# Global attention with its operands built on the chip, in one phase, instead of through DRAM in two

## The chip, the cores and the metric

One Trainium2 chip, all 8 of its cores. Each core runs the same program on its own data; nothing is exchanged between cores. The metric is the device time of the slowest core, in microseconds, from the start to the end of one execution.

## The reference

The input is x of shape 4 x 1024 x 128. Three blocks follow each other, each with a layer norm ahead: a feed-forward block (itself two layers of local attention and a gated MLP), a global attention, and the feed-forward block again.

```python
x = x + 0.5 * ffn(layernorm(x))
x = x + attn(layernorm(x))
x = x + 0.5 * ffn(layernorm(x))

# attn: 16 heads of 8 channels over all 1024 tokens, weights binarised
q, k, v = (split_heads(binlinear(x, W, b)) for W, b in ((Wq, bq), (Wk, bk), (Wv, bv)))
att = softmax(einsum('bhtd,bhsd->bhts', q, k) * 8 ** -0.5)
y = einsum('bhts,bhsd->bhtd', att, v)
return binlinear(y, Wp, bp)
```

The change concerns the attention `attn` alone. Its softmax needs for each query row the maximum over 1,024 keys, and its scores need more than bf16 precision.

## The kernel before

Two cores share a batch element. Each runs the first feed-forward over all 1,024 tokens (phase f0), computes the global attention for its own 640 query tokens (`TQ`, five tiles of 128) against all 1,024 keys, and runs the last feed-forward over its 640 tokens (f1). Phases are separated by a barrier of all engines. Within a phase each engine has its own instruction stream, written by hand, and semaphores order them. Each engine takes its instructions strictly in order.

**Operands.** A head has 8 channels. To get precision from bf16 matmuls, q and k are split into three bf16 parts each, and all nine products of parts are stacked along the contraction: 9 x 8 = 72 rows (`KROWS`). Row 72 holds ones in K and minus the row maximum in Q, so that the matmul itself subtracts the maximum; the rest of the 128 rows is ones in K and zeros in Q. `project_phase` computes q, k and v, splits them on ScalarE, VectorE and GpSimd, stores the parts to DRAM buffers (`scratch_k`, `scratch_q`) and loads them back in the stacked order, with each part repeated, by `load_keys` and `load_queries`. The heads 0 to 3 come first, the other twelve after them, all on SP's queue.

**The loop.** `attention_phase` goes over four groups of four heads (`QUADS`), in each over two chunks of queries (`CHUNKS`: 256 and 384 columns), in each over eight key tiles: 64 steps. Step g on TensorE:

- scores, two heads at a time, keys as stationary operand, into one of two slots of two PSUM banks (L1580); ScalarE takes the exponential of both heads at once (L1628);
- a share of the fills of a ring of three PSUM banks. A fill is the score block of one head, 128 queries x 512 keys, queries stationary (L1562), of which VectorE takes the maximum (L1646); or the turning of finished maxima into rows (`rows`, L1567); or the turning of a finished output (`out`, L1572);
- the products of the step before: probabilities times values in fp32, four heads in four column groups of the array, accumulated in one bank O over the eight key tiles (L1590).

`RingPlan` sets the order of fills: maxima run ahead of the scores that need them, 24 (`LEAD`) before the first step. When all maxima of a chunk are there, VectorE combines the two halves (L1667), TensorE turns them, VectorE copies them as rows (L1650), and SP moves them by one DMA into row 72 of Q (L1693). The first scores of a chunk wait for that DMA (`rows_in`). After eight key tiles ScalarE evicts O (L1620), TensorE turns it, VectorE divides by the sum (L1655, L1658).

Ahead of all this, `EarlyNorm` runs the attention's layer norm for the first 768 tokens and the turning of the binarised weights inside f0; VectorE copies the turned weights into `att_w` (L409, L411), which a wait of TensorE's queue (`w_ready`) needs.

## Time and profile before

| | us |
|---|---|
| median of 3 runs | 575.59 |
| lowest and highest | 575.11, 577.61 |
| the profiled execution, its own time | 574.13 |
| its span on the slowest core (core 2) | 571.7 |
| spans of the 8 cores | 566.7 to 571.7 |
| TensorE busy in the span | 451.4 (79%) |
| VectorE busy | 397.1 (69%) |
| ScalarE busy | 348.1 (61%) |
| GpSimd busy | 177.0 (31%) |

All positions in time are microseconds from the start of the span of core 2. f0 ends at about 220, the attention with its output projection at about 420, f1 fills the rest. A busy share is an average over the whole span. In a row of the timeline, "x4" are four instructions drawn as one piece; a bracket at the end tells how long the engine had been idle before it, and what ended that. The start to start distance of pieces on one engine is what a stream of them costs, and it can be less than their durations, which overlap. "f32" stands in these rows for fp32r operands too; the split weights and activations (`wqkv_high`, `w_low`, `f_hn_high`) are fp32r, whose matmuls take one pass, where fp32 takes several.

### The profile page before, as it was taken

Reading aid. Unit: us, or ns where it says so; the run is one execution under the profiler, and the core shown is the slowest. Engines: PE = TensorE matmul, PEld = TensorE weight load, DVE = VectorE, ACT = ScalarE, POOL = GpSimd, SP = SyncE. Lnnn points to the kernel's source line nnn. Section 1 sums busy time; section 2 is a strip of 40 time slices with the busy share of each in tenths; the row PEclk is TensorE's granted clock in tenths of the full one; section 3 lists DMA queues with packets and bytes.
Section 4 is the critical chain, followed back from the end, with each engine's and each line's share of the span. In section 5 each row is a group of like instructions: output and inputs, shape, how many; then the busy total and the mean of one; then the engine's idle time right before and its main releaser. Section 6 shows DMA issues by size and latency. Waiting matters only on the chain. (4 is left out here: it accounts for less than half of the span.)

```text
span 571.7 us, 10892 instructions; the slowest of 8 cores (566.7 to 571.7 us)
## 1 busy us (share of the span) xinstructions
PE 451.4 (79%) x4252; PEld 286.3 (50%) x4267; DVE 397.1 (69%) x602; ACT 348.1 (61%) x570; POOL 177.0 (31%) x130
## 2 busy tenths in 40 slices
PE   4588999999998876080099999999867988888875
PEld 1466777777776654010033333333235676667664
DVE  1777989888888747591089888883048588758852
ACT  4357878777787675200056667677645587676764
POOL 2177956666556103300000000000005465145400
PEclk9689999999999999665589999999967899998997
DMA  8610010011000000311100000000001110000000
GB/s 225 191 38 20 22 38 10 21 29 29 19 19 21 10 2 18 121 69 77 72 1 2 2 2 1 1 1 2 0 14 25 23 26 20 19 19 20 15 2 18
DMA packets 8176, 18.14 MB, mean 32 GB/s; under 512 B 1294, under 2 KB 2830, under 8 KB 7910
## 3 DMA queue, kind: packets, MB, share of 16 engines
q1 hardware_dynamic: 8126, 17.45, 10.6%
...
q14 instruction: 16, 0.13, 0.1%
...
## 5 line engine op out<-in xcount | busy, mean ns | idle before, releaser
L1628 ACT ACTIVATE att_probs<-psum 128x512 f32<-128x512 f32 (+1 forms) x128 | 83.1, 702 | 90.8 <-PE psum L1580 90.7
L1646 DVE TENSOR_REDUCE att_neg_half<-psum 128x1 f32<-128x512 f32 x160 | 102.5, 686 | 43.5 <-PE psum L1562 37.1
L669 POOL TENSOR_TENSOR f_h_low<-xs,f_h_high 64x256 fp32r<-64x256 f32 x16 | 11.2, 700 | 211.4 <-ACT f_h_high L928 210.9
L1580 PE MATMUL psum<-Q,K 128*128 128x256 bf16 (+1 forms) x256 | 47.4, 305 | 28.8 <-DMA Q<-att_m_rows 27.9
L687 POOL TENSOR_TENSOR f_rot<-f_rot 128x1024 f32<-128x1024 f32 x24 | 57.0, 2376 | 34.7 <-DVE f_rot L1083 34.1
L1562 PE MATMUL psum<-K,Q 128*128 128x512 bf16 x145 | 53.0, 420 | 15.8 <-DMA Q<-q_parts 14.2
L697 POOL TENSOR_TENSOR f_rot<-f_rot,f_rnorm 128x512 f32<-128x512 f32 x48 | 51.5, 1094 | 25.6 <-ACT f_rnorm L956 23.7
L679 POOL TENSOR_TENSOR f_rot<-f_rot,f_inverse 128x1024 f32<-128x1024 f32 x21 | 39.8, 1897 | 39.6 <-DVE f_inverse L1114 39.6
L1580 PEld LDWEIGHTS psum<-Q,K 128*128 128x128 bf16 x256 | 22.5, 99 | 52.9 <-issue 30.5
L1590 PE MATMUL psum<-att_probs,vq 128*9 128x256 f32 (+1 forms) x512 | 46.9, 439 | 0.5 <-ACT att_probs L1628 0.5
L1562 PEld LDWEIGHTS psum<-K,Q 128*128 128x128 bf16 x160 | 15.9, 100 | 47.4 <-DVE att_neg_half L1646 25.5
L716 PE MATMUL psum<-wqkv_high,f_h_high 128*128 128x512 f32 x68 | 33.6, 494 | 7.5 <-DVE f_rot L1083 4.9
L765 PE MATMUL psum<-ident,f_rot 128*128 128x128 f32 x208 | 32.9, 297 | 6.9 <-POOL f_rot L697 6.3
L1076 DVE TENSOR_TENSOR f_rot<-psum,tab 128x1024 f32<-128x1024 f32 x26 | 31.3, 1204 | 9.3 <-ACT f_sq L934 9.2
L974 ACT ACTIVATE f_probsT<-psum 128x1024 f32<-128x1024 f32 x26 | 26.6, 1022 | 17.4 <-PE psum L794 17.4
L1109 DVE TENSOR_REDUCE f_total<-f_rot 128x8 f32<-128x1024 f32 x26 | 31.6, 1216 | 7.8 <-ACT f_rot L968 7.7
L963 ACT ACTIVATE f_qkT<-psum 128x1024 f32<-128x1024 f32 x26 | 26.7, 1027 | 12.7 <-PE psum L765 12.6
L853 PE MATMUL psum<-f_hn_high,w_high 128*114 128x256 f32 (+1 forms) x84 | 26.5, 315 | 9.9 <-DVE f_hn L1136 4.3
L1098 DVE TENSOR_REDUCE f_neg_max<-psum 128x8 f32<-128x1024 f32 x26 | 31.6, 1217 | 3.2 <-PE psum L787 2.8
L1083 DVE TENSOR_TENSOR f_rot<-psum,tab 128x512 f32<-128x512 f32 x52 | 33.2, 681 | 0.0
L1146 DVE SCALAR_TENSOR_TENSOR f_u<-psum,b_all,f_u 114x256 f32<-114x256 f32 (+1 forms) x42 | 19.3, 463 | 19.8 <-ACT f_u L1008 17.8
L765 PEld LDWEIGHTS psum<-ident,f_rot 128*128 128x128 f32 x208 | 25.1, 151 | 14.6 <-POOL f_rot L697 10.2
...
## 6 DMA issues: line engine op xcount, KB each, us to landing
f_v_mix<-f_v_cur SPq DMA_DIRECT2D x48, 128.0 KB, 2.3
...
```

What stands on the lines that cost most here:

```text
L679: ops.tensor_tensor(probs, probs, inverse[:, n.s % 2, :].unsqueeze(2).broadcast_to([P, FH, P]), ALU.mult).then_inc(p_ready, 1)
L687: ops.tensor_tensor(rot[n.s % 4][:, :], rot[n.s % 4][:, :], rot2[n.s % 2][:, :], ALU.add).then_inc(add_done, 1)
L697: ops.tensor_tensor(qk, qk, rnorm[:, n.s % 2, i * FH:(i + 1) * FH].unsqueeze(2).broadcast_to([P, FH, FD]), ALU.mult).then_inc(done, 1)
L716: nc.tensor.matmul(out, high, w_high, start=True, stop=False)
L765: last = nc.tensor.transpose(pair(n)[:, i // 4, (i % 4) * P:(i % 4 + 1) * P], rot[n.s % 4][:, i * P:(i + 1) * P], m.ident[:, :])
L1083: last = nc.vector.tensor_tensor(dst[:, :, :, 32 * i:32 * i + 32], qk[:, :, :, 32 - 32 * i:64 - 32 * i], two[:, :, :, 32 * i:32 * i + 32], ...
L1098: nc.vector.tensor_reduce(most, scores, AX.X, ALU.max, negate=True).then_inc(max_ready, 1)
L1562: last = nc.tensor.matmul(bank[:, :], Q[qc][:, head(j, h), at], K[:, head(j, h), kc * 512:(kc + 1) * 512], start=True, stop=True)
L1580: last = nc.tensor.matmul(e_slot(e)[:, h % 2, 0:columns(qc)], K[:, head(j, h), kt * P:(kt + 1) * P], Q[qc][:, head(j, h), :], start=True, ...
L1590: last = nc.tensor.matmul(O[32 * h:32 * h + DH + 1, 0:columns(qc)], vq[:, kt, head(j, h), :], probs[:, g % 2, h, 0:columns(qc)], start=kt ...
L1628: nc.scalar.activation(probs[:, g % 2, 2 * e:2 * e + 2, 0:columns(qc)], e_slot(e)[:, :, 0:columns(qc)], ACT.Exp, scale=float(DH) ** -0.5). ...
L1646: last = nc.vector.tensor_reduce(neg_half[:, j, row, kc:kc + 1], bank[:, :], AX.X, ALU.max, negate=True)
```

## The change

`project_phase`, `load_keys`, `load_queries`, the DRAM buffers and `RingPlan` are gone; there is one phase from the norm to the last output.

- **Operands.** Each of q and k is split into two fp32r parts, a high and a low one. A head has four slots of eight rows: high x high, low x high, high x low, and one with the row of ones and the row of maxima; so 32 rows a head and four heads in 128 rows. `w_rows` holds the weights with each head's columns repeated for the slots, so that one fp32 projection of a quad writes all 128 rows. `k_stack[j]` is 128 x 1024 for four heads. `q_stack` has a block of 640 columns for each head, in which only that head's 32 rows are not zero, so that the same key stack serves all four heads. ScalarE rounds to the high part (`take_high`), VectorE computes the masked rest (L1566), and their sum, rounded again, is the stack: one add for keys, four adds of 32 partitions for queries (`finish_stack`). For the first quad VectorE does these, for the others GpSimd.
- **The ring** has two slots of two banks. A fill is now a head's 128 queries x 1024 keys in two matmuls, and one reduction of VectorE takes the maximum of it; there is nothing to combine. Stacks and values go through the ring as well.
- **Scores** go by single heads through three banks. A step of the 256-column chunk covers two key tiles, so there are 48 steps; an exponential is 384 or 512 columns wide, 192 of them. The order on TensorE in a step is: three heads' scores, half of the fills, the products of the step before, the fourth head's scores, the other fills.
- **Rows** of maxima go by four DMAs, one for each head, 512 bytes a query tile.
- **Order.** The first quad takes its narrow chunk first. `AttentionPlan` spreads the fills by the cost of a step, but forces a job's maxima and three more fills ahead of the job's first step.
- The query tokens' residual XQ is chosen on GpSimd; in f0 the copy of turned weights becomes two copies of 384 elements, and GpSimd clears the fourth slot.

```diff
-            self.nc.vector.tensor_copy(m.att_w[:, 0:2, :].rearrange("p i (d h) -> p i d h", d=DH),
-                                       m.bank[1][:, 0:2 * P].rearrange("p (i h d) -> p i d h", i=2, d=DH))
+            dve.wait_ge(self.late_weights.qkv_low, 3)
+            for i in range(2):
+                self.nc.vector.tensor_copy(m.w_rows[:, i, :, 0:PRODUCTS, :],
+                                           m.bank[1][:, i * P:(i + 1) * P].rearrange("p (h d) -> p h d", d=DH)
+                                           .unsqueeze(2).broadcast_to([P, H, PRODUCTS, DH]))
...
+            for first, count in ((NARROW, WIDE) if j == 0 else (WIDE, NARROW)):
+                self.jobs.append(Job(len(self.jobs), j, first, count))
+
+        ring = [("stack", 0, 1), ("stack", 0, 0)]
+        for job in self.jobs:
+            ring += [("max", job.n, qt, h) for qt in range(job.first, job.first + job.count) for h in range(4)]
+            ring.append(("rows", job.n))
+        for job in self.jobs[:-1]:
+            at = ring.index(("rows", job.n))
+            ring.insert(at + ROWS_AFTER, ring.pop(at))
+        ring.insert(ring.index(("rows", 0)) + 1, ("values",))
+        for j in range(1, QUADS):
+            firsts = [i for i, use in enumerate(ring) if use[0] == "max" and self.jobs[use[1]].quad == j]
+            for i in (0, 1):
+                ring.insert(firsts[0] - STACK_AHEAD, ("stack", j, i))
+
+        self.steps = [(job, kt) for job in self.jobs for kt in range(0, NT, job.keys)]
+        self.first_step = {job.n: next(i for i, (other, _) in enumerate(self.steps) if other is job) for job in self.jobs}
+        last_start = self.first_step[len(self.jobs) - 1] - 2
+        weights = [job.cost for job, _ in self.steps[:last_start]]
+        taken = ring.index(("rows", 0)) + 1 + GAP
+        self.before, self.fills = ring[:taken], []
+        for s, (job, kt) in enumerate(self.steps):
+            needed = ring.index(("rows", job.n)) + 1 + GAP
+            if s < last_start and kt == 0 and taken < needed:
+                self.fills[-1] += ring[taken:needed]
+                taken = needed
+            share = round((len(ring) - taken) * weights[s] / sum(weights[s:])) if s < last_start else 0
+            self.fills.append(ring[taken:taken + share])
+            taken += share
+        assert taken == len(ring)
+        for job in self.jobs[:-1]:
+            self.fills[self.first_step[job.n + 1] + 1].append(("out", job.n))
+        self.after = [("out", len(self.jobs) - 1)]
...
+        def finish_stack(engine, ops, n, done):
+
+            _, j, i = plan.stacks[n]
+            engine.wait_ge(ring_freed, plan.number[plan.stacks[n]] + 1)
+            if i:
+                ops.tensor_tensor(k_stack[j][:, :], high[:, n % 2, :].bitcast(FP32), rest[:, n % 2, :], ALU.add).then_inc(done, 1)
+                return
+            engine.wait_ge(q_clear, j % 2 + 1)
+            if j >= 2:
+                engine.wait_ge(e_filled, 4 * plan.steps_by(j - 2))
+            for h in range(4):
+                rows = slice(32 * h, 32 * h + 32)
+                engine.wait_ge(done, stack_count(n - 1) + h)
+                ops.tensor_tensor(q_stack[j % 2][rows, h, :], high[rows, n % 2, 0:TQ].bitcast(FP32), rest[rows, n % 2, 0:TQ],
+                                  ALU.add).then_inc(done, 1)
...
+            def scores(s, h):
+                job, kt = steps[s]
+                u = 4 * s + h
+                if u >= E_BANKS:
+                    pe.wait_ge(e_done, u - E_BANKS + 1)
+                for i in range(job.keys):
+                    last = nc.tensor.matmul(e_bank(u)[:, i * job.columns:(i + 1) * job.columns],
+                                            k_stack[job.quad][:, (kt + i) * P:(kt + i + 1) * P],
+                                            q_stack[job.quad % 2][:, h, job.tokens], start=True, stop=True)
...
+            for s, (job, kt) in enumerate(steps):
+                if kt == 0:
+                    pe.wait_ge(rows_in, 64 * (job.n + 1))
+                uses = plan.fills[s]
+                half = len(uses) // 2
+                for h in range(3):
+                    scores(s, h)
+                for use in uses[:half]:
                     fill(use)
+                if s:
+                    products(s - 1)
+                scores(s, 3)
+                for use in uses[half:]:
                     fill(use)
+            products(len(steps) - 1)
             for use in plan.after:
                 fill(use)
...
+            def take_high(use):
+                n, k = plan.stacks.index(use), plan.number[use]
+                _, j, i = use
+                act.wait_ge(ring_filled, k + 1)
+                if n >= 2:
+                    wait_stacked(act, n - 2)
+                nc.scalar.activation(high[:, n % 2, 0:width[i]], ring(k)[:, 0:width[i]], ACT.Identity, scale=m.sign[:, i:i + 1],
+                                     bias=signed_bias[:, i * QUADS + j:i * QUADS + j + 1]).then_inc(high_ready, 1)
...
+                elif use[0] == "stack":
+                    n = plan.stacks.index(use)
+                    _, j, i = use
+                    dve.wait_ge(high_ready, n + 1)
+                    if n >= 2:
+                        wait_stacked(dve, n - 2)
+                    last = nc.vector.tensor_scalar(rest[:, n % 2, 0:width[i]], bank[:, 0:width[i]],
+                                                   m.row_bias[:, i * QUADS + j:i * QUADS + j + 1], m.low[:, i:i + 1],
+                                                   ALU.add, ALU.mult)
...
+            for i in range(2):
+                at = slice(i * QUADS, (i + 1) * QUADS)
+                last = nc.gpsimd.tensor_scalar(signed_bias[:, at], m.row_bias[:, at], m.sign[:, i:i + 1], None, ALU.mult)
+            last.then_inc(bias_signed, 1)
+            for i in range(2):
+                nc.gpsimd.memset(q_stack[i][:, :, :].rearrange("p h t -> p (h t)").bitcast(FP32), 0.0).then_inc(q_clear, 1)
+            nc.gpsimd.memset(vq[:, :, :, DH:], 1.0).then_inc(ones_in, 1)
+            pool.wait_ge(stacked_first, 2)
+            nc.gpsimd.tensor_scalar(chosen_part[:, 0, :], m.X[:, 0:TQ], m.sel[:, 0:1], None, ALU.mult)
+            nc.gpsimd.tensor_scalar(chosen_part[:, 1, :], m.X[:, T - TQ:T], m.sel[:, 1:2], None, ALU.mult).then_inc(split_x, 1)
+            pool.wait_ge(split_x, 1)
+            nc.gpsimd.tensor_tensor(XQ[:, :], chosen_part[:, 0, :], chosen_part[:, 1, :], ALU.add).then_inc(chosen_x, 1)
+            for n in range(2, len(plan.stacks)):
...
+            for job in jobs:
+                sp.wait_ge(ring_freed, plan.number[("rows", job.n)] + 1)
+                for h in range(4):
+                    row = 32 * h + MAX_ROW
+                    sp.dma_start(q_stack[job.quad % 2][row:row + 1, h, job.tokens].rearrange("a (t q) -> a t q", q=P).bitcast(FP32),
+                                 m_rows[h * job.count:(h + 1) * job.count, job.n, :].bitcast(FP32)).then_inc(rows_in, 16)
```

VectorE at the start of the attention, before, from the norm's scaling on (`prj_rest` and `prj_parts_k` belong to the bf16 splits):

```order
L237 TENSOR_TENSOR normed<-psum,ln1b_rstd 128x256
L1349 TENSOR_SCALAR prj_first_part<-normed,small 128x640
L1351 SCALAR_TENSOR_TENSOR prj_normed_q<-normed,small,prj_first_part 128x640
L1360 SCALAR_TENSOR_TENSOR prj_rest<-psum,small,prj_parts_k 128x512
L1363 CAST prj_parts_k<-prj_rest 128x512
L1297 TENSOR_TENSOR prj_parts_k<-prj_rest,prj_parts_k 128x512
```

and after (`att_rest` is the masked rest of a stack, `att_high` the rounded part, L1559 the maxima):

```order
L248 TENSOR_TENSOR normed<-psum,ln1b_rstd 128x256
L1590 TENSOR_SCALAR att_chosen_part<-normed,small 128x640
L1592 SCALAR_TENSOR_TENSOR att_normed_q<-normed,small,att_chosen_part 128x640
L1594 MEMSET psum 128x512
L1566 TENSOR_SCALAR att_rest<-psum,small 128x1024
L1409 TENSOR_TENSOR att_k_stack<-att_high,att_rest 128x1024
L1566 TENSOR_SCALAR att_rest<-psum,small 128x640
L1417 TENSOR_TENSOR att_q_stack<-att_high,att_rest 32x640 x4
L1559 TENSOR_REDUCE att_neg_max<-psum 128x1 x9
L1575 CAST att_m_rows<-psum 8x128
L1570 TENSOR_TENSOR vq<-psum,small 128x128x8
```

The splits, the residual's choice and the combining of halves have left VectorE's queue; five sums into the first stacks have come in ahead of the first maximum.

TensorE before, two 384-column steps of the loop (L1580 scores, L1562 fills of the ring, L1590 products):

```order
L1580 MATMUL psum<-Q,K 128x384 x4
L1562 MATMUL psum<-K,Q 128x512 x2
L1590 MATMUL psum<-att_probs,vq 9x384 x4
L1562 MATMUL psum<-K,Q 128x512
L1580 MATMUL psum<-Q,K 128x384 x4
L1562 MATMUL psum<-K,Q 128x512 x2
L1590 MATMUL psum<-att_probs,vq 9x384 x4
```

and after, the end of the fourth step, step 3, which has ten fills (L1466 scores, L1440 maxima, L1478 products, L1452 turned maxima; a step of 256 columns has two key tiles, so eight score matmuls):

```order
L1466 MATMUL psum<-att_q_stack,att_k_stack 128x256 x2
L1440 MATMUL psum<-att_k_stack,att_q_stack 128x512 x2
L1466 MATMUL psum<-att_q_stack,att_k_stack 128x256 x6
L1440 MATMUL psum<-att_k_stack,att_q_stack 128x512 x10
L1478 MATMUL psum<-att_probs,vq 9x256 x8
L1466 MATMUL psum<-att_q_stack,att_k_stack 128x256 x2
L1440 MATMUL psum<-att_k_stack,att_q_stack 128x512 x2
L1452 MATMUL psum<-ident,att_neg_max 12x128
L1440 MATMUL psum<-att_k_stack,att_q_stack 128x512 x6
L1466 MATMUL psum<-att_q_stack,att_k_stack 128x384 x3
L1440 MATMUL psum<-att_k_stack,att_q_stack 128x512 x2
```

Four scores in a row have become three and, behind fills and products, one; five of the fills of step 3 stand ahead of the products of step 2, and the rest ahead of the first scores of 384 columns.

TensorE after, the two steps into which the stacks of the third quad fall (L1426 projects into the ring):

```order
L1440 MATMUL psum<-att_k_stack,att_q_stack 128x512 x2
L1478 MATMUL psum<-att_probs,vq 9x384 x4
L1466 MATMUL psum<-att_q_stack,att_k_stack 128x384
L1426 MATMUL psum<-normed,spare 128x512 x2
L1466 MATMUL psum<-att_q_stack,att_k_stack 128x384 x3
L1426 MATMUL psum<-att_normed_q,spare 128x512
L1426 MATMUL psum<-att_normed_q,spare 128x128
L1478 MATMUL psum<-att_probs,vq 9x384 x4
L1466 MATMUL psum<-att_q_stack,att_k_stack 128x384
L1452 MATMUL psum<-ident,att_neg_max 12x128
```

The key projection stands behind the last scores of its step and the query projection ahead of the next products.

## Rows read from the trace of the kernel before

**Rows 1.** Windows: us of busy time (instructions) by engine, then clock, DMA share, GB/s.

```profile
265.00:280.00 15.00, 0.00 (x0) 0.00 (x0) 0.00 (x0) 0.00 (x0) 0.00 (x0) 0.50 0.19 79
```

**Rows 2.** Waits, 220 to 286: us in total, times, longest.

```profile
PE psum L1580 <- DMA Q<-att_m_rows: 27.9, 1, 27.9
PE psum L1562 <- DMA Q<-q_parts: 14.2, 1, 14.2
```

**Rows 3.** Timeline, first scores: start, length, engine, line.

```profile
285.52 1.01 PE L1580 MATMUL psum<-Q,K 128*128 128x256 bf16 x4 [27.87 <-DMA Q<-att_m_rows]
```

**Rows 4.** Timeline, last division.

```profile
411.31 0.26 DVE L1658 TENSOR_TENSOR Y<-psum,att_rden 128x96 f32<-128x96 f32 x1
```

**Rows 5.** Timeline, one step of 384 columns.

```profile
342.53 0.81 PE L1580 MATMUL psum<-Q,K 128*128 128x384 bf16 x4 [0.16 <-ACT att_probs L1628]
343.06 1.51 ACT L1628 ACTIVATE att_probs<-psum 128x768 f32<-128x768 f32 x2 [0.66 <-PE psum L1580]
343.18 0.59 PE L1562 MATMUL psum<-K,Q 128*128 128x512 bf16 x2
343.60 1.99 DVE L1646 TENSOR_REDUCE att_neg_half<-psum 128x1 f32<-128x512 f32 x3 [0.17 <-PE psum L1562]
343.71 0.83 PE L1590 MATMUL psum<-att_probs,vq 128*9 128x384 f32 x8
344.47 0.39 PE L1562 MATMUL psum<-K,Q 128*128 128x512 bf16 x1
344.70 0.81 PE L1580 MATMUL psum<-Q,K 128*128 128x384 bf16 x4
```

**Rows 6.** Timeline, one step of 256 columns.

```profile
330.08 0.61 PE L1580 MATMUL psum<-Q,K 128*128 128x256 bf16 x4
330.51 1.08 ACT L1628 ACTIVATE att_probs<-psum 128x512 f32<-128x512 f32 x2 [0.44 <-PE psum L1580]
330.53 0.59 PE L1562 MATMUL psum<-K,Q 128*128 128x512 bf16 x2
...
331.05 0.62 PE L1590 MATMUL psum<-att_probs,vq 128*9 128x256 f32 x8
331.60 0.61 PE L1580 MATMUL psum<-Q,K 128*128 128x256 bf16 x4
```

**Rows 7.** Timeline, start of the project phase.

```profile
224.78 1.13 PE L1305 MATMUL psum<-normed,att_w 128*128 128x512 f32 x2 [1.03 <-DVE normed L237]
...
226.09 0.89 DVE L1351 SCALAR_TENSOR_TENSOR prj_normed_q<-normed,small,prj_first_part 128x640 f32<-128x640 f32 x1
```

**Rows 8.** Timeline of PE in f0: fp32r matmuls of 256 and 512 columns.

```profile
67.16 0.28 PE L856 MATMUL psum<-f_hn_low,w_high 128*114 128x256 f32 x1
67.28 0.40 PE L716 MATMUL psum<-wqkv_high,f_h_high 128*128 128x512 f32 x1
67.52 0.40 PE L717 MATMUL psum<-wqkv_low,f_h_high 128*128 128x512 f32 x1
```

**Rows 9.** The page, costliest groups: busy us, mean ns of one, idle before.

```profile
L697 POOL TENSOR_TENSOR f_rot<-f_rot,f_rnorm 128x512 f32<-128x512 f32 x48 | 51.5, 1094 | 25.6 <-ACT f_rnorm L956 23.7
...
L679 POOL TENSOR_TENSOR f_rot<-f_rot,f_inverse 128x1024 f32<-128x1024 f32 x21 | 39.8, 1897 | 39.6 <-DVE f_inverse L1114 39.6
...
L1098 DVE TENSOR_REDUCE f_neg_max<-psum 128x8 f32<-128x1024 f32 x26 | 31.6, 1217 | 3.2 <-PE psum L787 2.8
```

**Rows 10.** The page, DMA issues: KB each, us to landing.

```profile
f_v_mix<-f_v_cur SPq DMA_DIRECT2D x48, 128.0 KB, 2.3
```

**Rows 11.** Line L1693, issues on SP: ns shortest, median, longest.

```profile
L1693 SPq DMA_DIRECT2D Q<-att_m_rows x8: 643/718/739, 254.4 to 390.7; - x8
```

**Rows 12.** Windows of one us, as in rows 1.

```profile
289.00:290.00 1.00, 1.00 (x10) 0.13 (x8) 0.87 (x2) 0.36 (x1) 0.00 (x0) 0.50 0.00 0
...
291.00:292.00 1.00, 0.95 (x9) 0.44 (x12) 0.98 (x2) 0.76 (x2) 0.00 (x0) 1.00 0.00 0
```

**Rows 13.** Timeline, the copy of turned weights in f0.

```profile
203.22 0.41 DVE L409 COPY att_w<-psum 128x256 f32<-128x256 f32 x1
```

494 lines of the change are left out of this document (178 added, 316 removed).

## The prediction

> **What bounds the kernel now.** I read the windows first, then the waits of the gap they show, then single steps of the loop in the timeline. Fifteen microseconds, from 265 to 280, hold no instruction on any engine while the DMA engines run at a fifth of their share [rows 1]. The waits name the cause: before its first exponent scores (L1580) TensorE waits 27.9 us for the transfer of eight rows of maxima into Q, and ahead of that 14.2 us for the first stacks to come back from DRAM [rows 2]. The eight rows are 2 KB; they stand on the queue behind the bulk loads of the other twelve heads. The loop of 64 steps therefore starts at 285.5 [rows 3] and its last value is written at 411.6 [rows 4]. So there are two stretches: 220.9 to 285.5, which waits for DMA, and 126 us of loop.
>
> What ends last inside the loop is TensorE. A 384-column step: scores of four heads 0.65 us, two 512-column fills 0.53, products 0.76, one fill 0.23, next step 2.17 us after the first, with no idle on PE; VectorE drains at 0.60 to 0.66 a piece (1.99 for three) and ScalarE uses 1.51 of the 2.17 [rows 5]. A 256-column step is 1.52 us: 0.45, 0.52, 0.55 [rows 6]. Both kinds 32 times are 118 us of the 126.
>
> **Step 1, the start.** Everything up to the norm's second half stays. The projection of the last 512 tokens still begins at 224.8 and the query tokens are chosen at 226.98 (226.09 plus 0.89) [rows 7]. Then the new chain, all on chip. 1,024 PSUM columns on VectorE take 1.22 us alone [rows 9], and two adjoining ones, by the 512-column drains of [rows 5] (0.60 apart), 1.14. The key stack's rest is ready at about 228.7 and its sum (SBUF, 1,024 columns, same length) at 229.9. The query rest (640 columns, 0.8) ends at 230.7. Its four sums, each behind the one before, are the new serial piece: 4 x 0.87 = 3.5 us, so the first maximum is filled at about 234.3 and not at 243.4. Eight maxima of the first job and one of the next follow at VectorE's pace: 9 x 1.14 from 235.4 is 245.6; the row copy 0.3. The rows go by four DMAs where one went; SP took 0.72 us to issue one [rows 11], I take 0.5 to 0.7 for a smaller one and 2.2 us to landing, from the 2.3 of small copies without a queue ahead [rows 10]: 4.4 us, to 250.4. Values (1.2) and two maxima (2.3) hide under that. **The loop starts at 250.4, 35 us earlier.** The 31 us that the eight rows took cannot recur, since nothing bulky is on the queue.
>
> **Step 2, TensorE's work in the loop.** The fp32r matmuls of the feed-forward give the price: 256 columns 0.12 us apart, 512 columns 0.24 [rows 8]; bf16 512 columns were 0.23 [rows 5]. So four 384-column scores cost 0.70 (0.65 before), a whole maximum of 1,024 columns 0.47, a 256-column step now covers two key tiles: eight scores 0.94, products 2 x 0.55 = 1.10. To each step go 0.1 for the change to the fp32 products, which the 0.53 of [rows 5] holds above two times 0.215.
> - The Trainium skill (TensorE: Matmul & The Clock Gate, Back-to-back issue gap) gives N/2.4 + 2.5 ns, 216 ns for 512 columns, for one bf16 matmul behind another; by it the 138 fills of the loop would be 3 us cheaper than by the row.
>
> The stacks are new work: 1,024 key and 640 query columns in fp32 per four heads, about 3.0 us (half a key projection is a record of 1.1 alone [rows 7]); one quad before the loop, three in it. Steps 4 to 47: scores 32 x 0.70 + 12 x 0.94 = 33.7; products 24.3 + 13.2 = 37.5; 56 maxima 26.3; two stacks 6.0; turning outputs and rows 3.4; changes 5.0: **112 us**. Per column nothing is saved here, and the same work with the other steps is 129 us against the 116 that the same sum gives for before.
>
> **Step 3, what TensorE waits for.** Steps 0 to 2: 10.2 us of work, and 2.5 more because the clock is low. Before, the first steps ran at 0.50 until 290.6 and at 1.00 from 291 [rows 12], and the feeding of maxima holds it no better now (0.47 of 1.14 us busy at full speed). They end at 263. Step 3 has ten fills, because job 1's nine last maxima and its rows are pressed into it; nine at 1.14 make VectorE the limit there, to 274.2. The rows of job 1 are copied at 272.2 and land at 276.5: two more microseconds. I add 1.5 for a low clock after a stretch in which PE was 40% busy. From **278**: plus 112; plus 1.6 where the last eight steps have no fills and ScalarE sets the pace (four exponentials at 0.43, from 0.54 for 512 and 0.755 for 768 [rows 5, 6], with one handover: 1.8 against 1.56); 1.5 for evictions between exponentials; 4.0 for two stacks, since ScalarE takes a stack's high part behind the four exponentials of its step, then holds back the next step's, and VectorE's rest waits for it; 2.0 for rows that come three maxima before they are wanted (steps 24 and 36); 0.5 for POOL, whose four 640-column sums (about 1.3 each, between 1.09 and 1.90 [rows 9]) start only when quad 0's last scores are out. That is 399.6, and 3.4 for the last products, eviction and division: **403.0, 8.6 us before 411.6**.
>
> **Step 4, outside.** Two copies of 384 in place of one of 256 (0.41, [rows 13]) stand on VectorE ahead of w_ready, for which TensorE's queue waits, products and output projection behind it: 0.7 us. POOL's w_rows memset lies in its idle time. The smaller edits (no DRAM buffers, one barrier less, XQ on POOL) I cost at nothing: XQ has 150 us of cover. Sum: 574.13 - 8.6 + 0.7 = 566.2 for the profiled execution, whose time lies 1.5 under the median of 575.59. **Forecast: 567.7, rounded 568.**
>
> So the gap of 35 us is mostly given back: 13 us of PE work (8 of stacks, 5 of fp32r and switching) and some 15 of waits that a shorter ring and the crowded step 3 bring.
>
> **Rivals.**
> - **The waits hide.** If of the list in step 3 only the DVE-bound step 3 and its rows stay, the loop ends at 276.5 + 112 + 3.4 = 391.9, which is 557 as a median. For it: before, the full steps ran with no PE idle at all [rows 5, 6]. Against it: before, ScalarE held two heads in each of two slots of two banks; now three slots of one head. Chance 0.2.
> - **The exponential chain becomes the bound (slower).** Score h3 of a step comes behind a fill and the products, and score h2 of the next needs its exponential. With one fill between: 0.06 + 0.18 + 0.57 + 0.76 + 0.18 + 0.20 + 0.49 = 2.44 us against 2.50 of work; for 256 columns 3.04 against 3.14. The 0.20 is score to start on ScalarE (343.06 less 342.53 less two scores, [rows 5]). The cushion is 0.06 to 0.10; from 0.3 us more per step the case is decided: 44 x 0.25 = 11 us net, 579. For it: semaphore hops are read from idle engines here. Chance 0.15.
> - **In between**, half of that, and the result is no change: 573 to 578. Chance 0.17.
> - **POOL's start.** The built order has an extra library row (ISA) ahead of POOL's first multiply; ScalarE's first stack needs its bias. If it took 6 us the bias would come at 227.0, the high part of the keys 1 us later, and the loop 1 us later: 568.7, inside the forecast's range. Chance 0.3, on top of any case.
> - The Trainium skill (GPSIMD Engine Reference, Instruction dispatch) states about 6 us for the first call into freshly loaded code; no trace here shows it, since POOL waited 10 us anyway at its first one.
> - **The change doesn't do what it says**, loop start above 270 because the rows still queue: 0.02, 588.
>
> **How the numbers follow.** Forecast case (563 to 572.7): 0.46; waits hide 0.20; no change 0.17; slower 0.17 with the last rival. Differences under 0.5% (2.9 us) a measurement of this kernel cannot tell from none. Faster than 572.7: 0.66; within: 0.17; above 578.5: 0.17. The range is 556 to 579.
>
> **What would show it.** The first exponential at about 251 (right if within 2); first maximum at 234; step 3 an 11 us stretch of back-to-back 1,024-column reductions with ScalarE idle; 384-column steps with two fills at 2.5 us and PE without idle; a fill pair at 0.47. The chain rival shows as PE idle before L1466 released by ScalarE in most steps, over 0.2 us each. It would be wrong if a 1,024-column reduction over two banks is not 1.14, if fp32r weights do not load under the matmul before, or if the 32-row sums cost more than their columns.

## The result: 0.97% slower, and the profile after

The changed kernel takes 580.93 us (median of 5 runs, 580.53 to 597.56) against 575.59 for the kernel before in the same comparison: ratio 1.0097, 95% interval 1.0063 to 1.0130. Forecast was 568. Medians of some kernels below contain runs in which one die's clock was lower throughout (of e6 two of four, without which it took 580.06 and 584.61); ratios and traces leave these out. The profiled execution took 581.4 us. Positions are from core 2, whose span is 572.6 (of the eight 572.6 to 579.6), so that they stand beside the core 2 of before; medians of the eight cores are called so.

| median of the eight cores, us | before | after | predicted |
|---|---|---|---|
| f0 ends | 218.8 | 220.25 | +0.7 |
| first exponent scores | 285.5 | 254.85 | 250.4 |
| last division starts | 411.1 | 416.55 | 403.0 |
| between the two: the loop | 125.5 | 161.6 | 152.6 |

The forecast's 403.0 is the end of that division, which lies 0.2 us behind its start. So the start did come forward by 31 us, and the loop grew by 36. The timeline of core 2 from the new stacks to the first scores (to be set beside [rows 3, 7]); L1590 is the first step of choosing the query tokens, L1610 GpSimd's clearing of the query stacks, L1426 projects a stack, L1417 sums the queries, L1440 fills a maximum, L1559 reduces it, L1575 casts the rows, L1626 sends them, L1447 projects the values, L1466 are the scores:

```profile
221.82 4.40 POOL L1610 MEMSET att_q_stack<- 128x2560 f32 x2
...
224.62 2.21 DVE L1590 TENSOR_SCALAR att_chosen_part<-normed,small 128x640 f32<-128x640 f32 x1
...
227.80 2.50 PE L1426 MATMUL psum<-att_normed_q,spare 128*128 128x512 f32 x4 [2.04 <-DVE att_normed_q L1592]
...
232.32 3.85 DVE L1417 TENSOR_TENSOR att_q_stack<-att_high,att_rest 32x640 fp32r<-32x640 f32 x4
...
236.32 2.04 PE L1440 MATMUL psum<-att_k_stack,att_q_stack 128*128 128x512 f32 x4 [6.02 <-DVE att_q_stack L1417]
...
242.62 2.36 DVE L1559 TENSOR_REDUCE att_neg_max<-psum 128x1 f32<-128x1024 f32 x2 [0.18 <-PE psum L1440]
243.90 2.35 PE L1440 MATMUL psum<-att_k_stack,att_q_stack 128*128 128x512 f32 x4 [0.18 <-DVE att_neg_max L1559]
245.16 2.36 DVE L1559 TENSOR_REDUCE att_neg_max<-psum 128x1 f32<-128x1024 f32 x2 [0.18 <-PE psum L1440]
...
248.84 0.27 DVE L1575 CAST att_m_rows<-psum 8x128 fp32r<-8x128 f32 x1
248.98 3.78 PE L1447 MATMUL psum<-att_w,normed 128*128 128x128 f32 x16 [0.94 <-DVE att_neg_max L1559]
249.14 2.59 SPq L1626 DMA_DIRECT2D att_q_stack<-att_m_rows  x4
...
254.08 0.72 PE L1440 MATMUL psum<-att_k_stack,att_q_stack 128*128 128x512 f32 x2 [0.46 <-DVE vq L1570]
...
254.64 0.88 PE L1466 MATMUL psum<-att_q_stack,att_k_stack 128*128 128x256 f32 x6
```

The rows of maxima wait behind nothing now. But two maxima take 2.54 us (242.62 to 245.16), 1.27 each and not 1.14. In every pair VectorE waits 0.18 for TensorE and TensorE 0.18 for VectorE: a pair's fills last as long (2.35) as the reading of them (2.36), so neither hides the handover. Nor do the first scores wait for the rows: they come right behind the values' projection (3.78) and two more maxima, with 0.46 of waiting for VectorE and none for a DMA. The windows say why TensorE is slow; columns as in [rows 1]:

```profile
230.00:254.00 24.00, 15.63 (x39) 8.67 (x38) 17.45 (x18) 0.88 (x1) 6.24 (x3) 0.51 0.00 0
254.00:258.00 4.00, 3.81 (x17) 2.56 (x17) 3.42 (x4) 2.06 (x4) 0.00 (x0) 1.00 0.01 4
```

The granted clock averages 0.51 from 230 to 254, nearly all of it the lower of the two levels (1.2 GHz); from 254 to 258, with the first scores at 254.64, it is 1.00 (2.4 GHz). Ahead of the first fill TensorE had done 0.30 us of work in the 6 us from 230 to 236.

One more stretch shows in these lines. VectorE's L1590 takes 2.21 us, where the same work (L1349) took 1.29 before; it ends at 226.83, behind GpSimd's clearing of the stacks and a short one after it (to 226.49).

In the loop, PE of a 384-column step with two fills, beside [rows 5]:

```profile
324.88 0.72 PE L1466 MATMUL psum<-att_q_stack,att_k_stack 128*128 128x384 f32 x3
325.45 0.63 PE L1440 MATMUL psum<-att_k_stack,att_q_stack 128*128 128x512 f32 x2
326.01 0.83 PE L1478 MATMUL psum<-att_probs,vq 128*9 128x384 f32 x8
326.77 0.44 PE L1466 MATMUL psum<-att_q_stack,att_k_stack 128*128 128x384 f32 x1
327.05 0.62 PE L1440 MATMUL psum<-att_k_stack,att_q_stack 128*128 128x512 f32 x2
327.51 0.72 PE L1466 MATMUL psum<-att_q_stack,att_k_stack 128*128 128x384 f32 x3
```

2.63 us from 324.88 to 327.51, without idle; I had 2.50. That is not where most is lost. One quad's stacks, from the key fill to the first maximum that gets through behind them (L1519 is ScalarE's high part, L1566 VectorE's rest, L1409 GpSimd's key sum):

```profile
295.44 1.88 PE L1426 MATMUL psum<-normed,spare 128*128 128x512 f32 x4
...
297.36 1.20 ACT L1519 ACTIVATE att_high<-psum,att_signed_bias,small 128x1024 fp32r<-128x1024 f32 x1 [1.23 <-PE psum L1426]
297.68 1.24 PE L1426 MATMUL psum<-att_normed_q,spare 128*128 128x512 f32 x4
298.46 1.24 ACT L1542 ACTIVATE att_probs<-psum 128x384 f32<-128x384 f32 x3
298.66 1.34 DVE L1566 TENSOR_SCALAR att_rest<-psum,small 128x1024 f32<-128x1024 f32 x1 [2.82 <-issue]
...
299.62 0.44 PE L1466 MATMUL psum<-att_q_stack,att_k_stack 128*128 128x384 f32 x1
...
300.08 2.35 POOL L1409 TENSOR_TENSOR att_k_stack<-att_high,att_rest 128x1024 fp32r<-128x1024 f32 x1 [29.61 <-DVE att_rest L1566]
...
300.10 0.49 ACT L1542 ACTIVATE att_probs<-psum 128x384 f32<-128x384 f32 x1 [0.39 <-PE psum L1466]
300.49 0.88 ACT L1519 ACTIVATE att_high<-psum,att_signed_bias,small 128x640 fp32r<-128x640 f32 x1
...
301.46 0.94 DVE L1566 TENSOR_SCALAR att_rest<-psum,small 128x640 f32<-128x640 f32 x1 [1.45 <-ACT att_high L1519]
...
302.45 0.74 PE L1440 MATMUL psum<-att_k_stack,att_q_stack 128*128 128x512 f32 x2 [1.38 <-DVE att_rest L1566]
```

The key fill holds its slot of the ring from 295.44 to 300.00 (4.6 us), the query fill from 297.68 to 302.40 (4.7), where a maximum holds one for the 0.5 of its fill and VectorE's 1.2. The query stack's high part waits for the step's exponentials, from 298.92 to 300.49, and the fourth of these waits in turn for a score that TensorE takes only behind the products (299.62). Meanwhile VectorE stands still for 2.82 and 1.45 us although maxima are due, and every piece that waits for another engine stretches the steps. Both engines' idle time here is time lost, while over the whole loop each has plenty of it.

### The profile page after: what moved, and what is told of

Same layout as the page of the kernel before. It is cut to its first block and busy times, and to the rows that moved or that the text cites. A ratio compares the mean times of both kernels' runs of the same rounds, so it can differ in the third digit from the quotient of the medians.

```text
span 579.6 us, 10852 instructions; the slowest of 8 cores (572.6 to 579.6 us)
## 1 busy us (share of the span) xinstructions
PE 482.1 (83%) x4291; PEld 327.7 (57%) x4291; DVE 392.1 (68%) x514; ACT 357.3 (62%) x637; POOL 204.3 (35%) x148
## 5 line engine op out<-in xcount | busy, mean ns | idle before, releaser
L1542 ACT ACTIVATE att_probs<-psum 128x384 f32<-128x384 f32 (+1 forms) x192 | 89.5, 528 | 80.3 <-PE psum L1466 77.5
L1559 DVE TENSOR_REDUCE att_neg_max<-psum 128x1 f32<-128x1024 f32 x80 | 95.3, 1221 | 34.3 <-PE psum L1440 34.3
L1440 PE MATMUL psum<-att_k_stack,att_q_stack 128*128 128x512 f32 x160 | 58.6, 457 | 18.1 <-DVE att_q_stack L1417 6.0
L1466 PE MATMUL psum<-att_q_stack,att_k_stack 128*128 128x256 f32 (+1 forms) x256 | 63.9, 350 | 2.9 <-DMA att_q_stack<-att_m_rows 1.6
L1466 PEld LDWEIGHTS psum<-att_q_stack,att_k_stack 128*128 128x128 f32 x256 | 42.1, 192 | 40.9 <-ACT att_probs L1542 27.3
L1440 PEld LDWEIGHTS psum<-att_k_stack,att_q_stack 128*128 128x128 f32 x160 | 30.5, 215 | 28.8 <-DVE att_neg_max L1559 14.5
L1478 PE MATMUL psum<-att_probs,vq 128*9 128x256 f32 (+1 forms) x512 | 46.0, 457 | 0.7 <-ACT att_probs L1542 0.7
L686 POOL TENSOR_TENSOR f_h_low<-xs,f_h_high 64x256 fp32r<-64x256 f32 x16 | 11.2, 702 | 94.8 <-ACT f_h_high L945 94.2
L1093 DVE TENSOR_TENSOR f_rot<-psum,tab 128x1024 f32<-128x1024 f32 x26 | 31.3, 1204 | 8.5 <-ACT f_sq L951 8.4
L1409 POOL TENSOR_TENSOR att_k_stack<-att_high,att_rest 128x1024 fp32r<-128x1024 f32 x3 | 7.1, 2361 | 78.9 <-DVE att_rest L1566 78.9
```

Of the source, the lines that this page charges most:

```text
L1440: last = nc.tensor.matmul(ring(k)[:, kc * 512:(kc + 1) * 512], q_stack[j % 2][:, h, qt * P:(qt + 1) * P], k_stack[j][:, kc * 512:(kc + 1) ...
L1466: last = nc.tensor.matmul(e_bank(u)[:, i * job.columns:(i + 1) * job.columns], k_stack[job.quad][:, (kt + i) * P:(kt + i + 1) * P], q_stac ...
L1478: last = nc.tensor.matmul(O[32 * h:32 * h + DH + 1, 0:job.columns], vq[:, kt + i, 4 * job.quad + h, :], probs[:, (4 * s + h) % PROBS, i * ...
L1542: nc.scalar.activation(probs[:, u % PROBS, 0:job.keys * job.columns], e_bank(u)[:, 0:job.keys * job.columns], ACT.Exp, scale=float(DH) ** ...
L1559: last = nc.vector.tensor_reduce(neg_max[:, job.quad, row:row + 1], bank, AX.X, ALU.max, negate=True)
```

## The experiments

Times are medians of the whole kernel; each ratio is to the kernel before of its own comparison. "Of after" is the kernel after with one edit. The start of the first scores and the loop are medians of the eight cores of the traced execution.

| kernel | median, us | ratio to before [95%] | first scores | loop |
|---|---|---|---|---|
| before | 575.59 | 1 | 285.5 | 125.5 |
| after | 580.93 | 1.0097 [1.0063, 1.0130] | 254.9 | 161.6 |
| e1_rows_other_queue (of before) | 567.34 | 0.9853 [0.9797, 0.9908] | 261.1 | 141.2 |
| e1b_rows_and_quads (of before) | 552.24 | 0.9586 [0.9541, 0.9631] | 260.0 | 126.9 |
| e2_bf16_stacks | 570.72 | 0.9912 [0.9879, 0.9946] | 252.5 | 151.7 |
| e3_one_stack | 559.46 | 0.9713 [0.9686, 0.9739] | 255.0 | 140.5 |
| e7_no_sums | 576.55 | 1.0024 [1.0010, 1.0037] | 255.2 | 160.2 |
| e9_no_high | 570.83 | 0.9937 [0.9917, 0.9957] | 255.6 | 152.1 |
| e10_high_on_vector | 575.51 | 0.9990 [0.9960, 1.0021] | 254.8 | 157.7 |
| e8_stacks_apart | 581.72 | 1.0102 [1.0068, 1.0136] | 258.2 | 159.9 |
| e5_warm_start | 577.04 | 1.0035 [1.0020, 1.0050] | 253.0 | 161.9 |
| e4_half_exp | 583.17 | 1.0126 [1.0094, 1.0158] | 258.7 | 158.8 |
| e6_wide_first | 588.24 | 1.0136 [1.0060, 1.0211] | 259.9 | 158.6 |
| e11_three_mends | 561.75 | 0.9769 [0.9722, 0.9816] | 250.4 | 148.0 |

Start and loop do not add up to the whole. What lies behind the last division, f1 above all, has the same code in all these kernels and takes 156.3 to 164.5 us on the cores of their traces, longer where the granted clock of that stretch is lower (156.4 at 0.94, 160.5 at 0.89, 164.5 at 0.83). Its median of the eight cores is 157.3 in before, 160.1 in after, 157.2 in e5 and in e7, 156.4 in e10. So a few us of a kernel's time can come from there and not from its edit; what an edit does to the attention is read from the last two columns.

### Was the gap of 35 us the queue's?

e1_rows_other_queue: the kernel before, its rows of maxima issued from GpSimd's queue.

```diff
-            for j in range(QUADS):            # in sp's program
-                    sp.wait_ge(ring_freed, plan.number[("rows", j, qc)] + 1)
-                    sp.dma_start(Q[qc][MAX_ROW:MAX_ROW + 1, ...
...
+        @block.gpsimd
+        def _(pool):
+                    pool.wait_ge(ring_freed, plan.number[("rows", j, qc)] + 1)
+                    pool.dma_start(Q[qc][MAX_ROW:MAX_ROW + 1, ...
```

> The kernel before with one edit: the eight transfers of row maxima are issued from GpSimd's queue instead of SP's. Theory 'queueing': the eight rows of the first chunk were late only because they stood behind the bulk loads, so the first exponent scores start near 258 instead of 285.5. But the maxima of the second group of heads, due from the fifth step on, need the bulk loads, which still land as a whole at about 284, so TensorE stops there: 5 steps earlier done, 6 to 9 us gained, 567 to 570. Rival 'bandwidth': the DMA engines were saturated by the bulk loads, the rows land at 284 whatever their queue, and the time stays at 575.

The waits of its core 2 from 220 to 300, beside [rows 2]:

```profile
PE psum L1562 <- DMA Q<-q_parts: 27.3, 2, 14.7
...
PE psum L1580 <- DMA Q<-att_m_rows: 3.7, 1, 3.7
```

and the window in which its first rows go (at 254.7). In the same window before has the same DMA share of 0.19 and 81 GB/s:

```profile
250.00:260.00 10.00, 6.36 (x13) 1.22 (x12) 8.60 (x16) 0.00 (x0) 0.70 (x1) 0.66 0.19 81
```

The rows' wait fell from 27.9 to 3.7 us while the bulk loads went on beside them, and the loop started at 261.1. It was the queue, not the bandwidth. But a second wait for the stacks, 14.7 us, came up inside the loop (141.2 and not 125.5), for the twelve heads whose loads had so far been hidden by the gap.

e1b_rows_and_quads also splits those loads by quad, with a semaphore each:

```diff
-            for i in range(PARTS):
-                load_keys(sp, i, slice(4, H), K, scratch_k, stack_in[2])
+            for j in range(1, QUADS):
+                for i in range(PARTS):
+                    load_keys(sp, i, slice(4 * j, 4 * j + 4), K, scratch_k, stack_in[1 + j])
```

> As the run before, and the bulk loads of twelve heads are split into three groups of four heads, each with a semaphore of its own, so that the second group can be used once its third of the data is in. Theory 'queueing': first group in by about 257, the others 10 us apart, ahead of their maxima; the loop starts at 258 and runs its 126 us; 27 us gained, 547 to 552, so the whole gap of the kernel before goes without touching operands. Rival 'bandwidth': the split makes more and smaller descriptors, the loads take longer, and less than 10 us are gained (565 or more).

Its loop is 126.9 again, and the start stays at 260.0: 552.2 us, 4.1% under the kernel before and the fastest of all kernels here. The time is 0.2 us outside the 547 to 552 expected. Some 25 of the 31 us by which the change brings the start forward are had by a queue and a semaphore for each quad, without one more instruction on TensorE.

### What do the stacks in the loop cost?

e3_one_stack leaves out the stacks of quads 1 to 3 (their maxima and scores read quad 0's keys and a constant tile as queries).

```diff
-        for j in range(1, QUADS):
-            ...
-                ring.insert(firsts[0] - STACK_AHEAD, ("stack", j, i))
...
-                    wait_stacked(pe, 2 * j + 1)
+                    wait_stacked(pe, 1)
```

> The changed kernel without the stacks of the second to fourth group of heads: no projection, no rounding and no sums for them in the loop; their maxima and scores are multiplied from the first group's keys and a weight tile, their rows of maxima go to a tile that nobody reads. This leaves out operands of 12 heads. Theory: the stacks in the loop cost 8.5 us of TensorE's work and about as much again in waits (ScalarE's rounding between exponentials, VectorE's rest behind it, GpSimd's sums of 6.4 us, and a clock that falls in the wait near 345): 12 to 17 us go, 564 to 569. Rival: the waits were hidden or come back elsewhere and only the work goes, 7 to 9 us, 572 to 574.

More than was expected: 21.1 us of the loop, 7.0 per stack. The steps show where (core 2, from one step's first exponential to the next):

| us in steps | 0 to 3 | 4 to 13 | 14 to 23 | 24 to 47 |
|---|---|---|---|---|
| after | 24.9 | 35.0 | 34.4 | 63.8 |
| e3, without stacks | 18.6 | 26.3 | 28.9 | 63.7 |
| e9, no sums, no high part | 23.0 | 31.2 | 31.3 | 63.7 |
| e5, clock held up ahead | 24.9 | 35.2 | 34.9 | 63.8 |

Each of the first three groups holds one quad's stacks, and each gets longer by 5.5 to 8.7 us; the last, which has none, does not change by more than 0.1.

e7_no_sums keeps the projections and drains of the stacks and leaves out the sums on GpSimd; maxima and scores of quads 1 to 3 read what they read in e3.

```diff
-            for n in range(2, len(plan.stacks)):
-                finish_stack(pool, nc.gpsimd, n, stacked)
```

> The kernel after, with the stacks of quads 1 to 3 projected, rounded by ScalarE and drained by VectorE as before, but not summed on GpSimd; scores and maxima of those quads use quad 0's keys and a constant query tile, so that nothing waits for a sum. Without those stacks altogether the loop is 140.5 us, with them 161.6 (median of cores): 7.0 us each, where I had put 3.0 of work and 1.33 of waits. Theory A (handovers in the ring: a stack fill holds one of the two slots until ScalarE is through with four exponentials and VectorE behind it has drained): nearly all of the 7 us stays, loop 157 to 161, kernel 576 to 580. Theory B (GpSimd's sums, 2.4 + 6.4 us in a row, for which TensorE waits): about half goes, loop 150 to 153, kernel 568 to 572.

Only 1.4 us of the loop go, so the sums are not it (the kernel is 4.4 faster, but in its trace 2.9 of that lie behind the last division). They are late where my prediction put them, but once, in the timeline of after:

```profile
307.18 6.42 POOL L1417 TENSOR_TENSOR att_q_stack<-att_high,att_rest 32x640 fp32r<-32x640 f32 x4 [4.75 <-DVE att_neg_max L1559]
...
313.75 0.70 PE L1440 MATMUL psum<-att_k_stack,att_q_stack 128*128 128x512 f32 x2 [1.52 <-POOL att_q_stack L1417]
```

e9_no_high leaves out ScalarE's high parts of these stacks too.

```diff
-                    if use[0] == "stack":
-                        take_high(use)
...
-                    dve.wait_ge(high_ready, n + 1)
+                    dve.wait_ge(high_ready, min(n + 1, 2))
```

> As the run without sums, and ScalarE's high parts of the stacks of quads 1 to 3 are left out too: VectorE drains a stack fill as soon as TensorE has written it. Loop without sums 160.2 us, without these stacks at all 140.5, so 19.7 us are left between, of which TensorE's own projections are 3 times 3.0 = 9 and VectorE's drains 3 times 2.3. Theory A (the slot of the ring waits for ScalarE, which is behind four exponentials): 6 to 9 us go, loop 151 to 154, kernel 567 to 571. Theory B (the projections and drains themselves, and the way the planner spreads what is left, cost the 20 us): 0 to 2 us go, 575 to 577.

8.1 us go, within theory A. So, left out in this order, the 7.0 us of a stack are 3.9 of projecting and draining (152.1 less 140.5, by three), 2.7 for ScalarE's high part and 0.5 of sums.

e10_high_on_vector is the same with a complete result: VectorE takes the high parts of quads 1 to 3.

```diff
+                        nc.vector.tensor_scalar(high[:, n % 2, 0:width[i]], bank[:, 0:width[i]], m.sign[:, i:i + 1],
+                                                signed_bias[:, i * QUADS + j:i * QUADS + j + 1], ALU.mult, ALU.add)
```

> The kernel after, complete, with the high parts of the stacks of quads 1 to 3 taken by VectorE ahead of the rest instead of by ScalarE. VectorE has 6.8 us more work, 3 times (1.34 + 0.94), and is 65% busy in the loop. Theory A (handover to ScalarE): 3 to 6 us faster than after, since what a slot waits falls by two to three us and rises by one, 575 to 578. Theory B (work): VectorE is longer on each stack fill and TensorE waits for it, 1 to 4 us slower than after, 582 to 585.

5.4 us faster than after, 3.9 of them in the loop, with 6.8 us more work on VectorE. Its timeline for the stack shown above (L1564 is the high part):

```profile
294.94 1.34 DVE L1564 TENSOR_SCALAR att_high<-psum,small,att_signed_bias 128x1024 fp32r<-128x1024 f32 x1 [1.52 <-PE psum L1426]
...
296.20 1.33 DVE L1566 TENSOR_SCALAR att_rest<-psum,small 128x1024 f32<-128x1024 f32 x1
...
297.46 0.93 DVE L1564 TENSOR_SCALAR att_high<-psum,small,att_signed_bias 128x640 fp32r<-128x640 f32 x1
...
298.31 0.93 DVE L1566 TENSOR_SCALAR att_rest<-psum,small 128x640 f32<-128x640 f32 x1
...
299.29 0.74 PE L1440 MATMUL psum<-att_k_stack,att_q_stack 128*128 128x512 f32 x2 [0.63 <-DVE att_rest L1566]
```

The four drains follow each other without a gap, and TensorE waits 0.63 where it waited 1.38.

e8_stacks_apart puts each key stack six uses ahead of its query stack.

```diff
-                ring.insert(firsts[0] - STACK_AHEAD, ("stack", j, i))
+                ring.insert(firsts[0] - STACK_AHEAD - 6 * i, ("stack", j, i))
```

> The kernel after, with each key stack of quads 1 to 3 put six uses of the ring earlier than its query stack, where both came one behind the other. The work is the same. Theory A (two stack fills in a row hold both ring slots): one stall of 1 to 2 us less per quad, 3 to 6 us faster than after, 575 to 578. Theory B (it is GpSimd's sums that are late): the key sum of 2.4 us is out of the way early, the four query sums stay, 2 to 4 us faster, so the two are told apart by where it waits: under B the wait for GpSimd at the first maximum of a quad stays and under A the idle time behind a stack fill halves. Against both: one more fill stands ahead of the loop, 1.3 us later start.

Neither expectation: no faster. The loop is 1.7 us shorter and starts 3.3 later. Steps 0 to 3 take 20.7 us and not 24.9, since quad 1's key stack now stands ahead of the loop, but steps 4 to 13 take 37.5 and not 35.0. That two stack fills come in a row is hardly what costs.

e2_bf16_stacks stores stacks and rows as bf16, which gives up the precision that the scores need; it only shows what fp32r costs.

```diff
-        k_stack = [sb(f"k_stack{j}", [P, T], FP32R) for j in range(QUADS)]
+        k_stack = [sb(f"k_stack{j}", [P, T], BF16) for j in range(QUADS)]
```

> The changed kernel with key stacks, query stacks and rows in bf16 instead of fp32r: the two parts of an operand are rounded to 8 bits, which gives up the precision of the scores; the order of all engines is the same. Theory 'TensorE's price': a 384-column step with two fills falls from 2.63 to 2.35 to 2.45 us, a 1,024-column fill at low clock from 1.20 to 0.9, and 8 to 13 us go (568 to 573). Rival 'chain' (exponentials behind single-head banks set the pace): steps stay at 2.6 and less than 2 us go.

10 us faster than after; the loop is 9.9 shorter and starts 2.4 earlier. Some of the start is not TensorE's: GpSimd's clearing of the smaller buffers ends at 224.69, ahead of VectorE's L1590, which takes 0.56 us here and 2.21 in after. The step with two fills, to be set beside the 2.63 of after:

```profile
319.32 0.65 PE L1466 MATMUL psum<-att_q_stack,att_k_stack 128*128 128x384 bf16 x3
319.81 0.59 PE L1440 MATMUL psum<-att_k_stack,att_q_stack 128*128 128x512 bf16 x2
320.34 0.83 PE L1478 MATMUL psum<-att_probs,vq 128*9 128x384 f32 x8
321.10 0.34 PE L1466 MATMUL psum<-att_q_stack,att_k_stack 128*128 128x384 bf16 x1
321.27 0.59 PE L1440 MATMUL psum<-att_k_stack,att_q_stack 128*128 128x512 bf16 x2
321.71 0.65 PE L1466 MATMUL psum<-att_q_stack,att_k_stack 128*128 128x384 bf16 x3
```

2.39: the four scores took 0.57 + 0.28 in fp32r and take 0.49 + 0.17 in bf16, the four half maxima 0.56 + 0.46 and 0.53 + 0.44. It is the 384-column scores that are dear in fp32r, above all the one that follows the products. Its weight load starts with it and not under the products (after):

```profile
326.77 0.19 PEld L1466 LDWEIGHTS psum<-att_q_stack,att_k_stack 128*128 128x128 f32 x1 [0.64 <-ACT att_probs L1542]
```

From the loads of TensorE's weights, grouped by line, 282 to 420, of after:

```profile
L1466 PEld LDWEIGHTS psum<-att_q_stack,att_k_stack 128*128 128x128 f32 x221 | 36.1, 189 | 37.7 <-ACT att_probs L1542 26.7 <-issue 4.3 <-DMA att_q_stack<-att_m_rows 2.6
```

and of e2, 282 to 405:

```profile
L1466 PEld LDWEIGHTS psum<-att_q_stack,att_k_stack 128*128 128x128 bf16 x217 | 19.0, 97 | 46.0 <-ACT att_probs L1542 32.3 <-issue 3.6 <-DMA att_q_stack<-att_m_rows 3.4
```

An fp32r load of 128 by 128 takes 189 ns, a bf16 one 97. The difference of 92 ns is near the 0.11 us by which that score differs; that the load is the cause is argued from this, no run separates the two.

### The clock, the exponentials, the short first job

e5_warm_start keeps TensorE busy before the loop with products that nobody reads.

```diff
             for use in plan.before[1:]:
+                fillers(26 if use == plan.before[2] else 2)
                 fill(use)
```

> The kernel after, with 26 extra 512-column fp32r products ahead of the first maximum and two ahead of each other use before the loop; they go to a bank nobody reads and only keep TensorE busy. After ran at 0.50 from 230 to 250 and at 0.67 to 260, and its first three steps took 11.2 us. If the low clock there is what costs (a full maximum 1.20 us of TensorE, at or above VectorE's pace), the loop starts 1 to 1.5 us earlier and steps 0 to 2 lose 2 to 3 us: 576 to 578. If VectorE sets the pace anyway: 579.5 to 581.

The window of its core 2, and in its timeline VectorE's maxima ahead of the loop and TensorE's projection of the values:

```profile
230.00:254.00 24.00, 23.54 (x103) 16.27 (x101) 19.57 (x20) 2.07 (x4) 6.28 (x3) 0.98 0.00 1
```

```profile
238.10 8.01 DVE L1564 TENSOR_REDUCE att_neg_max<-psum 128x1 f32<-128x1024 f32 x7 [0.88 <-PE psum L1444]
...
248.43 2.05 PE L1451 MATMUL psum<-att_w,normed 128*128 128x128 f32 x16 [0.30 <-DVE att_neg_max L1564]
```

At a clock of 0.98 instead of 0.51 seven maxima take 8.01 us, 1.14 each, which is my term, and the values' projection 2.05 and not 3.78; from the first fill to the first scores it takes 15.0 us and not 18.3. Since the extra products make the first fill itself later, the loop starts 1.9 earlier. Steps 0 to 3 are 24.9 us in both (table above), but this does not show that a low clock there would cost nothing: in after it was 1.00 from 254 on, and the first scores came at 254.6. The 2.5 us that I had charged there were not due, because the clock was not low. (On two of the eight cores of after, 0 and 4, it rose only by 256; there the first three steps are no longer than on core 2.) The kernel is 3.9 faster than after, of which 1.9 are the earlier start; the loop is no shorter, and in the traces the median core is 2.9 faster behind the last division, where the two kernels are the same.

e4_half_exp takes every exponential over half its columns and so leaves out half of that work.

```diff
-                    nc.scalar.activation(probs[:, u % PROBS, 0:job.keys * job.columns], e_bank(u)[:, 0:job.keys * job.columns],
+                    nc.scalar.activation(probs[:, u % PROBS, 0:job.keys * job.columns // 2], e_bank(u)[:, 0:job.keys * job.columns // 2],
...
+            nc.gpsimd.memset(probs[:, :, :], 1.0)
```

> The kernel after, with each exponential taken over half of its columns only (the other half of the probabilities is a constant, so half of ScalarE's exponentials are left out). Rival of the prediction, the chain score, exponential, score of the next step as the bound: 7 to 11 us faster, 570 to 574, since each exponential is some 0.16 to 0.33 us shorter. If TensorE's own work and the ring bound the loop: only the last eight steps without fills (four exponentials set their pace) and the handovers of stacks behind four exponentials gain, 3 to 5 us, 576 to 578.

The whole is no faster, because the loop starts 3.8 us later. GpSimd's memset of the other half lies beside VectorE's L1590, which now takes 5.66 us (2.21 in after, 1.29 before) and again ends 0.34 us behind GpSimd's last memset:

```profile
225.29 5.66 DVE L1590 TENSOR_SCALAR att_chosen_part<-normed,small 128x640 f32<-128x640 f32 x1
226.82 3.51 POOL L1611 MEMSET att_probs<- 128x4096 f32 x1
```

The loop itself is 2.8 us shorter, where the rival had the kernel 7 to 11 faster, and 2.3 of these lie in steps 24 to 47. Steps 0 to 23, which hold the stacks, take 94.5 us against 94.8. So it is not the length of the exponentials that delays a stack's high part but their place: it stands behind the fourth, and this behind a late score. The chain of exponentials is not what bounds it; where fills are missing, at its end, ScalarE's part shows (after):

```profile
407.48 2.14 ACT L1542 ACTIVATE att_probs<-psum 128x512 f32<-128x512 f32 x4 [0.55 <-PE psum L1466]
...
410.09 2.06 ACT L1542 ACTIVATE att_probs<-psum 128x512 f32<-128x512 f32 x4 [0.46 <-PE psum L1466]
```

2.61 us for such a step.

e6_wide_first lets quad 0 begin with its wide job, which gives the crowd of fills in step 3 eight steps' room.

```diff
-            for first, count in ((NARROW, WIDE) if j == 0 else (WIDE, NARROW)):
+            for first, count in (WIDE, NARROW):
...
-                ring.insert(firsts[0] - STACK_AHEAD, ("stack", j, i))
+                ring.insert(firsts[0] - (5 if j == 1 else STACK_AHEAD), ("stack", j, i))
```

> The kernel after, complete, with quad 0's three wide query tiles first (eight steps of 384 columns in place of four of 256 columns and two tiles, twelve maxima ahead of the loop and not eight) and quad 1's stacks five uses ahead of their first maximum and not eight, so that they stay in the loop. If the crowd in the first four steps (12.2 us of TensorE's work at full clock, 25.0 in the trace, the same with TensorE kept at full clock) is what the short first job costs: the loop starts 5 us later, and 8 to 11 us of waiting go, 574 to 578. If that waiting only moves (the same fills at VectorE's pace later): 580 to 586.

The start comes 5.0 us later, the loop is 3.0 us shorter. The twelve steps of quad 0 take 49.5 us where they took 52.5 (core 2); their order is another, so shorter stretches can't be set side by side. The stretch at VectorE's pace mostly moves, as the second expectation has it.

e11_three_mends joins the edits of e10, e5 and e2.

> The kernel after, complete, with three edits at once: the high parts of the stacks on VectorE (5.4 us faster than after alone), TensorE kept busy ahead of the loop (3.9), stacks and rows in bf16 (10.2). If the three act on separate things, their sum counts: 580.9 - 19.5 = 561.4, 559 to 564. If VectorE is what ends last in part of the loop, as in the crowded first four steps, the faster TensorE work of bf16 stacks finds less to gain with VectorE's longer stack drains: 564 to 568. Either way it stays slower than the kernel before with its rows on another queue and its loads in three parts (552.2).

561.75 against a sum of 561.4: the three costs lie apart. Start and loop say the same: by the single edits 250.6 and 148.1, measured 250.4 and 148.0. So edited, and with the scores' precision given up, the change is 2.3% faster than before, and still 9.5 us behind e1b.

## Why the prediction was wrong

It forecast 568 in a range up to 579; 580.9 lies beyond it. The difference of 13 us is, by the medians of the cores, 4.5 in the start and 9.0 in the loop, and small terms outside.

**Step 1, the start: right in kind, 4.5 us too early.** The gap went, as forecast, and the rows had nothing ahead of them. On core 2 it is 4.2, in two parts.
- The first fill came at 236.3 and not 234.3. VectorE's choice of the query tokens ended 0.8 later, since L1590 took 2.21 us beside GpSimd's clearing of the stacks; I had left GpSimd out of this chain. The query projection ran at the low clock, 2.50 us against 1.24 in the loop, and the four query sums took 3.85 and not 3.5.
- From there to the first scores it took 18.3 and not 16.1. I charged a low clock to steps 0 to 2 and none to the chain before them, and it was the other way round: 0.51 from 230 to 254, 1.00 in the first scores. At the high clock this stretch takes 15.0 (e5), so the clock costs 3.3 of it: a maximum takes 1.27 and not 1.14, the projection of the values 3.78 and not 2.05. I had hidden the values under the landing of the rows, 4.4 us; it is the values and two maxima behind them that end last, 5.5 us after the copy of the rows.

**Step 2, TensorE's work: 5% too low per step.** 2.63 and not 2.50 for the full step. Maxima cost what I took (1.02 with the change of type inside); four 384-column scores cost 0.85 and not 0.70. I read the price of fp32r from streams of 256 and 512 columns [rows 8] and took columns for the price, where a score comes alone behind the products. Without the stacks the loop was to be 152.6 - 9.0 - 4.0 - 0.5 = 139.1 and measured 140.5 (e3). That the two agree to 1.4 us is luck. Up to the end of step 3 it was to be 24.6 and was 19.0, the rest was to be 114.5 and was 121.5. Too high at first: 2.5 for a low clock that was not there, and the crowded step 3. Too low behind it: the full steps, and the last eight, in which at most one fill is left. There I took 1.8 us for 384 columns, and such steps took 1.9 to 2.2; one of 256 columns took 2.61.

**Step 3, the stacks: the term that failed.** I had 3.0 of work for each of three, 4.0 of waits for two of them and none for the one in steps 0 to 3, and 0.5 for GpSimd: 13.5 us. It is 21.1 (e3). The mechanism that I named, ScalarE's high part behind the exponentials of its step and VectorE's rest behind it, is the right one; its size was not: 8.1 in all and not 4.0, 2.7 for each of three and not 2.0 for each of two. That the exponentials hold it back by their place in the queue and not by their length (e4), I did not see. And 3.0 was TensorE's time alone (3.1 in the rows above); with the drains, for which the ring of two slots waits as well, it is 3.9. GpSimd's sums cost 1.4 in all and not 0.5. The three make 7.6 of the loop's 9.0 us.

**Step 4, outside.** Over all traces f0 ends at 218.8 to 219.4 in the three kernels with before's code and at 220.1 to 220.8 in those with after's (medians of the cores): 1.3 and not 0.7. The two copies take 1.01 us against 0.41 [rows 13], which is 0.6; the cause of the rest is open. f1 I took as unchanged. On the median core what follows the last division grew by 2.8 us, at a granted clock of 0.90 and not 0.93; on the slowest core, which sets the time, it is 160.4 before and 160.2 after.

**The rivals.** "The waits hide" is out: they did the opposite. The chain rival named the right sign and nearly the right time (579) for the wrong reason: in the full steps PE has no idle time for ScalarE, and half exponentials return 2.8 us of the loop. I had no rival in which the stacks hold the ring, though the sum was there to be made: fill, high part and rest in a row are 1.88 + 1.20 + 1.34 = 4.4 us for one slot of two, of which a maximum in a full step needs one every 1.3 us. GpSimd's start did not show: its first two multiplies took 0.58 us together on core 0, at 223.05. The Trainium skill (GPSIMD Engine Reference, Instruction dispatch) has about 6 us for a first call into freshly loaded code; this trace shows no such time there.
